# Row maxima that lead the exponentials by 30 steps instead of 40, and an opening that interleaves normalisation, transposes and logits

**Trace summary.** The page is one execution under the profiler, slowest core; times in us unless marked ns, Lnnn a source line. Parts: engine busy times, 40 slices in busy tenths (PEclk is TensorE's granted clock), DMA queues, the critical chain, the costliest instruction groups (busy, mean ns, idle before and its releaser), DMA issues.

```text
span 576.4 us, 11759 instructions
## 1 busy us (share of the span) xinstructions
PE 459.6 (80%) x3606; PEld 294.0 (51%) x3658; DVE 488.9 (85%) x1775; ACT 353.3 (61%) x679; POOL 393.6 (68%) x511
## 2 busy tenths in 40 slices
PE   0380575786799899989999899989999886877875
PEld 0270111433376576666676667656676654434432
DVE  6948698699679989999899989998999986898672
ACT  0236010455576777787877777688877854556871
POOL 9341777777356977598667866698578857777750
PEclk9985655799899999999999999999999999999996
DMA  8966937515431264215621354116421365465661
GB/s 253 360 209 112 210 129 162 149 46 136 122 76 49 58 142 94 65 31 121 123 66 48 85 114 104 51 28 149 111 60 30 92 104 139 121 157 135 179 175 48
DMA packets 71945, 66.89 MB, mean 116 GB/s; under 512 B 9627, under 2 KB 63643, under 8 KB 69787
## 3 DMA queue, kind: packets, MB, share of 16 engines
q1 hardware_dynamic: 67787, 57.74, 40.2%
q0 software_dynamic: 4096, 8.40, 5.5%
HBM read 37.65 MB, written 28.45 MB: 115 GB/s over the span
## 4 chain that ended last, share of the span: by engine, by line
DVE 46%; PE 21%; POOL 14%; issue 9%; DMA 6%; ACT 2%; SPq 1%; DVEq 0%; POOLq 0%
DVE bank L803 16%; POOL sorted_d L558 11%; DVE lin L871 6%; PE bank L1030 6%; DVE glu L867 4%; DMA xall<-xn_d 4%; DVE lin L881 3%; DVE rowmax L803 3%; PE bank L1102 3%; PE bank L992 2%; PE bank L1080 2%; PE bank L1004 2%; PE bank L1090 1%; DVE xall L725 1%; PE bank L963 1%
## 5 line engine op out<-in xcount | busy, mean ns | idle before, releaser
L803 DVE CUSTOM_DVE_ANT_0 bank<-bank,mask 128x512 f32<-128x512 f32 (+3 forms) x512 | 239.8, 512 | 41.2 <-PE bank L992 40.1
L608 ACT ACTIVATE probs<-bank 128x512 f32<-128x512 f32 x320 | 187.6, 603 | 87.7 <-PE bank L973 65.0
L992 PE MATMUL bank<-ks,qs 96*128 96x512 bf16 (+3 forms) x512 | 133.2, 324 | 50.5 <-DVE rowmax L803 29.7
L546 POOL TENSOR_SCALAR lin<-lin,xall 128x128 f32<-128x128 f32 x144 | 90.8, 640 | 76.0 <-DVE lin L871 76.0
L963 PE MATMUL bank<-qs,ks 128*128 128x384 bf16 (+3 forms) x460 | 103.3, 295 | 3.8 <-ACT probs L608 2.2
L992 PEld LDWEIGHTS bank<-ks,qs 96*128 96x128 bf16 x512 | 44.2, 101 | 102.5 <-DVE rowmax L803 66.7
L1030 PE MATMUL bank<-probs,vs 128*16 128x512 f32 (+3 forms) x1024 | 85.2, 453 | 2.3 <-ACT probs L608 0.7
L558 POOL DMA_INDIRECT sorted_d<-xall,index x64 | 64.0, 1001 | 32.7 <-issue 19.1
L803 DVE DVE_READ_ACCUMULATOR2_ANT rowmax<- 128x1 f32 x512 | 71.2, 139 | 0.0
L669 ACT COPY xall<-weights 128x840 f32 x72 | 64.2, 892 | 4.4 <-issue 3.8
L963 PEld LDWEIGHTS bank<-qs,ks 128*128 128x128 bf16 x512 | 47.4, 99 | 34.9 <-issue 4.1
(11 more groups left out here) (157 smaller groups left out, 708.7 us busy)
## 6 DMA issues: line engine op xcount, KB each, us to landing
parts_d<-parts SPq DMA_DIRECT2D x16, 384.0 KB, 4.5
ks<-parts_d SPq DMA_DIRECT2D x96, 64.0 KB
sorted_d<-probs SPq DMA_DIRECT2D x4, 1152.0 KB, 8.5
xs<-sorted_d SPq DMA_DIRECT2D x72, 64.0 KB, 2.5
y_d<-slot SPq DMA_DIRECT2D x72, 64.0 KB, 1.5
xall<-in_x SPq DMA_DIRECT2D x16, 256.0 KB, 4.7
xp<-xnT_d SPq DMA_DIRECT2D x14, 256.0 KB, 2.9
qs<-parts_d SPq DMA_DIRECT2D x16, 192.0 KB
```

Of the source, the lines that this page charges most:

```text
L546: nc.gpsimd.tensor_scalar(lin[:, a % HBUF, at], lin[:, a % HBUF, at], chosen[:, a % WBUF, LIN_B + c:LIN_B + c + 1], None, ALU.add).then_in ...
L608: nc.scalar.activation(dst, src, ACT.Exp, scale=float(DH) ** -0.5).then_inc(exp_done, 1)
L803: ins = v.tensor_tensor_reduce(out=scores, in0=scores, in1=mask[:, S - w:S], scale=1.0, scalar=LEAST, op0=ALU.add, op1=ALU.max, accum_out= ...
L992: ins = nc.tensor.matmul(out[:, col:col + w], qs[par][0:MROW, h, P * qt:P * (qt + 1)], ks[par][0:MROW, h, 0:w], start=True, stop=True, ski ...
```

**Starting point.**

- median of three runs: 575.28 us (574.9 to 576.27)
- the profiled execution: time, span: 578.22 us, 576.4 us
- VectorE (DVE) busy: 488.9 us, 85%
- TensorE (PE) busy: 459.6 us, 80%
- GpSimd (POOL) busy: 393.6 us, 68%
- ScalarE (ACT) busy: 353.3 us, 61%

**Reference program.**

```python
xn = layernorm(x)
Q, K, V = split_heads(xn @ W_KQV.T)          # 16 heads of 8, rope on Q and K
s = softmax(mask(Q @ K.T / sqrt(8))) @ V @ W_O.T
t = xn * rsqrt(mean(xn*xn) + eps) * norm_scale
top_v, top_i = top_k(t @ gate_w + gate_b, 2)
w = softmax(top_v)                           # weights of the two experts
h = swiglu(t @ w1[e] + b1[e]);  y = h @ w2[e] + b2[e]
g = silu(xn + sum over both experts of w * y)
out = x + s * g
```

**Patch.** The row maxima lead the exponentials by `SKEW` = 30 steps, so that ten steps of maxima move from ahead of each stage into it, and the last ten of batch 7 fall in the last stage, which uses four score banks only from step `WIDE` on. In the opening, normalisation, transposes and logits go batch by batch. Batch 0's rope and split stand ahead of routing, with the split on VectorE. Batch 0's stacks are issued ahead of routing, and batch 1's behind the split of the first half of batch 0's maxima. The additions of constants use broadcast tensors, the memsets of the odd stacks wait for the normalised rows, and five matmuls of zeros run ahead of the transposes.

```diff
+SKEW = 30
+WIDE = STEPS - SKEW + 2
...
-CUT_BY_DVE = (2,)
+CUT_BY_DVE = (0, 2)
...
+    for b in range(B):
+        put(-2, 2 * b, "norm", b)
+        put(-2, 2 * b, "T", b)
+        put(-2, 2 * b + 1, "xnT", b)
+        put(-2, 2 * b + 1, "xnout", b)
+        put(-2, 2 * b + 3, "logits", b)
+        put(-2, 24, "xnTout", b)
+    for c in range(2):
+        put(-2, 3 + 2 * c, "Q", (0, c))
+        put(-2, 10 + 2 * c, "rope", (0, c))
+    put(-2, 1, "gate", 0)
+    for name, k in (("sum", 13), ("hi", 14), ("rest", 15), ("mid", 15), ("low", 17), ("parts", 18)):
+        put(-2, k, name, 0)
+    for half in range(2):
+        put(-2, 19, "stack", (0, half))
+    put(-2, 16, "ms", 0)
+    put(-2, 19, "rr", 0)
+    put(-2, 20, "rank", 0)
+    put(-2, 20, "route", 0)
+    put(-2, 22, "rowt", 0)
+    put(-2, 22, "clear", 0)
+    put(-2, 22, "e2", 0)
+    put(0, 2, "pvzero", 0)
+    put(-2, 39, "wload", 0)
...
-        for c in range(2):
-            put(i, q0 + 2 * c, "Q", (b, c))
-        apart = (4, 7, 8, 11, 12) if i >= 0 else (4, 5, 7, 8, 10)
-        for name, k in zip(("sum", "hi", "rest", "mid", "low"), apart):
-            put(i, q0 + k, name, b)
-        put(i, 24 if b == 1 else q0 + 11 if b == 0 else q0 + 15, "parts", b)
-        put(i, 25 if b == 1 else q0 + 12 if b == 0 else q0 + 17, "stack", (b, 0))
-        put(i, 39 if b > 1 else 26 if b == 1 else q0 + 13, "stack", (b, 1))
+        if b > 0:
+            for c in range(2):
+                put(i, q0 + 2 * c, "Q", (b, c))
+                put(i, q0 + 2 * c, "rope", (b, c))
+            apart = (4, 7, 8, 11, 12) if i >= 0 else (4, 5, 7, 8, 10)
+            for name, k in zip(("sum", "hi", "rest", "mid", "low"), apart):
+                put(i, q0 + k, name, b)
+            put(i, 35 if b == 1 else q0 + 15, "parts", b)
+            put(i, 36 if b == 1 else q0 + 17, "stack", (b, 0))
+            put(i, 39 if b > 1 else 37, "stack", (b, 1))
 
         for f in range(2):
-            k = 20 * (f + 1)
+            k = 20 * (f + 1) + STEPS - SKEW
...
-    put(-2, 5, "logits", 0)
-    put(-2, 6, "rank", 0)
-    put(-2, 6, "route", 0)
-    put(-2, 39, "wload", 0)
-    put(-2, 12, "rowt", 0)
-    put(-2, 12, "clear", 0)
-    put(-2, 14, "e2", 0)
...
-        LOGIT_BANK, RANK_BANK = S_BANK
+        T_BANKS, LOGIT_BANK, RANK_BANK = (0, 2, 3), PV_BANK, 1
...
-            return bank[:, k % 4 if b == B - 1 else ST_BANK[k % 2], :]
+            return bank[:, k % 4 if b == B - 1 and k >= WIDE else ST_BANK[k % 2], :]
...
-            for par in range(2):
-                nc.gpsimd.memset(ks[par][:, :, :].bitcast(F32), BF16_ONES).then_inc(stacks_made[par], 1)
-                nc.gpsimd.memset(qs[par][:, :, :].bitcast(F32), 0.0).then_inc(stacks_made[par], 1)
+            nc.gpsimd.memset(ks[0][:, :, :].bitcast(F32), BF16_ONES).then_inc(stacks_made[0], 1)
+            nc.gpsimd.memset(qs[0][:, :, :].bitcast(F32), 0.0).then_inc(stacks_made[0], 1)
...
+                        pool.wait_ge(rows_ready, NT)
+                        nc.gpsimd.memset(ks[1][:, :, :].bitcast(F32), BF16_ONES).then_inc(stacks_made[1], 1)
+                        nc.gpsimd.memset(qs[1][:, :, :].bitcast(F32), 0.0).then_inc(stacks_made[1], 1)
...
-            link(v.tensor_scalar(va[:, :], mv[:, :, 1], EPS, None, ALU.add))
+            dve.wait_ge(consts_made, CONSTS)
+            link(v.tensor_tensor(va[:, :], mv[:, :, 1], eps[:, :].to_broadcast([P, NT]), ALU.add))
...
-                dve.wait_ge(logits_ready, 1)
-                dve.wait_ge(consts_made, CONSTS)
+                dve.wait_ge(logits_ready, B)
...
+                    elif name == "norm":
+                        for t in range(NQ * a, NQ * (a + 1)):
+                            v.tensor_scalar(xall[:, t, :], xall[:, t, :], mv[:, t, 0:1], rs[:, t:t + 1],
+                                            ALU.subtract, ALU.mult).then_inc(rows_ready, 1)
+                    elif name == "gate":
+                        dve.wait_ge(small_in, 16 * SMALL_LOADS)
+                        link(v.tensor_tensor(gate[:, :], gate[:, :], scale[:, :].to_broadcast([P, E]), ALU.mult))
+                        assert n_r[0] == R_GATE
+                    elif name == "ms":
+
+                        link(v.tensor_tensor(rt[:, :], rs[:, :], rs[:, :], ALU.mult))
+                        link(v.tensor_tensor(rt[:, :], rt[:, :], mv[:, :, 1], ALU.mult))
+                        link(v.tensor_tensor(va[:, :], rt[:, :], eps[:, :].to_broadcast([P, NT]), ALU.add))
+                        assert n_r[0] == R_MS
+                    elif name == "rr":
+                        rsqrt(rr[:, :], 2)
+                        assert n_r[0] == R_RR
+                    elif name == "pvzero":
+                        v.memset(bank[:, PV_BANK, :], 0.0).then_inc(pv_zeroed, 1)
...
-                    elif name == "Q":
+                    elif name == "rope":
...
-                if -1 <= i < B - 1:
-                    row_maxima(i + 1, k)
+                if 0 <= i * STEPS + k + SKEW < B * STEPS:
+                    row_maxima(*divmod(i * STEPS + k + SKEW, STEPS))
...
-            for b in range(B):
-                pe.wait_ge(rows_ready, NQ * (b + 1))
-                if b >= 4:
-                    pe.wait_ge(xnT_copied, b - 3)
-                for t in range(NQ):
-                    ins = nc.tensor.transpose(bank[:, b % 4, P * t:P * (t + 1)], xall[:, NQ * b + t, :], ident[:, :])
-                ins.then_inc(xnT_ready, 1)
+            pe.wait_ge(zeroed, 1)
+            pe.wait_ge(r_dve, 1)
+            for n in range(WARM_UP):
+                nc.tensor.matmul(bank[:, T_BANKS[0], :], ident[:, :], zero[:, 0:512], start=True, stop=True)
...
+                if b == 0 and k == 0:
+                    pe.wait_ge(routed, 1)
+
                if b == B - 1 and k in (WIDE + 2, WIDE + 3):
                     pe.wait_ge(max_done, st_units(b, STEPS - 1))
                 else:
-                    atleast(pe, exp_done, st_units(b, k) - (4 if b == B - 1 and k >= 4 else 2))
+                    atleast(pe, exp_done, st_units(b, k) - (4 if b == B - 1 and k >= WIDE + 4 else 2))
...
-                    if name == "logits":
-                        pe.wait_ge(xnT_copied, B)
+                    if name == "T":
+                        pe.wait_ge(rows_ready, NQ * (a + 1))
+                        atleast(pe, xnT_copied, a - 2)
+                        for t in range(NQ):
+                            ins = nc.tensor.transpose(bank[:, T_BANKS[a % 3], P * t:P * (t + 1)], xall[:, NQ * a + t, :], ident[:, :])
+                        ins.then_inc(xnT_ready, 1)
+                    elif name == "logits":
+                        pe.wait_ge(xnT_copied, a + 1)
                         pe.wait_ge(r_dve, R_GATE)
-                        for t in range(NT):
+                        for t in range(NQ * a, NQ * (a + 1)):
                             ins = nc.tensor.matmul(bank[:, LOGIT_BANK, E * t:E * (t + 1)], xnT[:, P * t:P * (t + 1)], gate[:, :],
...
-                if -1 <= i < B - 1:
-                    score_queries_by_keys(i + 1, k)
+                if 0 <= i * STEPS + k + SKEW < B * STEPS:
+                    score_queries_by_keys(*divmod(i * STEPS + k + SKEW, STEPS))
```

More of the change, by code:

```diff
@@ L178 @@
 YBUF = 3
+WARM_UP = 5
 MIX = 7
@@ L255, in build @@
         scale, gate = sb("scale", [P, 1]), sb("gate", [P, E])
+        eps, three_halves = sb("eps", [P, 1]), sb("three_halves", [P, 1])
         gate_b = sb("gate_b", [P, E])
@@ L383, in _ @@
                 sp.dma_start(z_d[q], zero).then_inc(zero_rows, 16)
-            for b in range(B):
[L386 to L390, removed]
             for i, k, events in steps():
                 for name, a in events:
-                    if name == "xv":
+                    if name == "xnout":
+                        sp.wait_ge(rows_ready, NQ * (a + 1))
+                        sp.dma_start(xn_rows[a], xall[:, NQ * a:NQ * (a + 1), :]).then_inc(xn_out, 16)
+                    elif name == "xnTout":
+                        sp.wait_ge(xnT_copied, a + 1)
+                        sp.dma_start(xnT_d[:, a * S:(a + 1) * S], xnT[:, a * S:(a + 1) * S]).then_inc(xnT_out, 16)
+                    elif name == "xv":
                         if a == 0:
@@ L514, in _ @@
             made(nc.gpsimd.memset(onef, 1.0))
+            made(nc.gpsimd.memset(eps[:, :], EPS))
+            made(nc.gpsimd.memset(three_halves[:, :], 1.5))
             assert n_made[0] == CONSTS
-            for par in range(2):
-                nc.gpsimd.memset(ks[par][:, :, :].bitcast(F32), BF16_ONES).then_inc(stacks_made[par], 1)
-                nc.gpsimd.memset(qs[par][:, :, :].bitcast(F32), 0.0).then_inc(stacks_made[par], 1)
+            nc.gpsimd.memset(ks[0][:, :, :].bitcast(F32), BF16_ONES).then_inc(stacks_made[0], 1)
+            nc.gpsimd.memset(qs[0][:, :, :].bitcast(F32), 0.0).then_inc(stacks_made[0], 1)
             for i, k, events in steps():
@@ L581, in _ @@
```

(29 more changed lines are left out.)

**Outcome.** Faster: a run takes 1.4% less time than it did.

The changed kernel takes 568.16 us (median of four runs, 567.04 to 569.88) against 575.09 us for the kernel before in the same comparison. By the medians it is 6.9 us faster. The ratio is 0.9858, with a 95% interval of 0.9818 to 0.9897, which is 5.9 to 10.5 us of 575.09 and holds the 6.9 us. The profiled execution of it took 567.18 us, with a span of 565.3 us. The profiled execution of before, 578.22 us, lies 3 us above its median, so the two traces differ by more than the medians do.

A forecast was written before the change was run, and what follows sets the result against it. Bounds: routing and 64 GpSimd scatters up to about 155 us, then VectorE, near the end the load and mixing chain. Terms: -8 + 5.5 = -2.5 us; with some more hidden at the end, 571.8 us, range 564 to 578.

The forecast's parts named there:

- 8 us gained in the opening: Opening chain: routing ends near 51 us rather than 58.8, scatters keep their length, first expert tile comes about 8 us earlier.
- The addition of eps: Opening chain: the 128x32 addition takes 6.20 us, a like one 0.19; new form and shorter memset queue save about 6 us.
- Start and end of routing: Opening: routing starts near 34.5 us rather than 42 and ends near 51 rather than 58.8.
- The skew's gain: Before batch 0's exponentials: ten steps of maxima, 9.7 us, leave, but only lengthen the wait for the scatters; nothing gained.
- The skew's cost: Last stage: ten steps return; about four hide behind the 5.29 us load, some 5.5 us stay on the path.
- The other side: Routing gains only 3 us, all ten steps lie on the last stage's path: about 582 us; chance of slower 0.20.

**Why the prediction was right, and which term was mis-sized.**

The forecast was 571.8 us (564 to 578), from 8 us gained in the opening and 5.5 us lost in the last stage, with a little taken off that loss. The kernel took 568.16 us, ratio 0.9858 to the kernel before: the right side and inside the range. The gain is 6.9 us by the medians, about twice the 3.5 us forecast, and the smaller loss in the last stage makes up most of the difference.

- **Main cause.** Routing ends 8.9 us earlier (49.90 us instead of 58.81), the 64 scatters on GpSimd follow it without a gap and take as long as ever, and the expert tiles wait for the last one (143.29 us instead of 152.38). With the new opening alone and the lead of 40 the kernel had a ratio of 0.9842, the whole gain; with the lead of 30 alone it had 1.0037; with the scatters of the changed kernel held back by nine memsets, about 9 us, it had 1.0064. The new opening brings batch 0's exponentials forward as well (84.85 us with the lead of 40, 96.96 before). Before, the exponential ahead of the first copy of expert weights had ended at 152.97 us, hardly after the last scatter, so earlier scatters alone would have met that wait; this is argued from the traces, not tried.
- **The addition of eps.** The forecast took about 6 us off for it, as a wait beside GpSimd's memsets. It measured 5.4 us (the addition ends at 14.41 us instead of 19.83). With the old addition and the four memsets put back, the addition took 5.93 us, routing ended at 59.75 us and the kernel had a ratio of 1.0048, so without this pair the new opening gains nothing. With the five matmuls of zeros left out as well, routing ended at 57.33 us, 1.5 us ahead of the kernel before. The form and the memsets were undone together in these runs, but rows of the traces speak for either alone being enough: an addition of eps in the new form took 0.19 us in the midst of a memset (28.27 to 31.78 us), and one in the old form with no memset beside it took 0.18 us. The Trainium skill, "SBUF — State Buffer", section "SBUF: two separate sides", says that VectorE in a two-port mode and GpSimd take a shared port pair as an exclusive lock, the loser blocking. The trace agrees that the addition was blocked beside GpSimd: it ended 0.05 us after the last memset (19.83 and 19.78 us). That it ran in such a mode no row shows.
- **Start and end of routing.** Forecast near 34.5 and 51 us, measured 34.35 and 49.90. Both came close, but in part by luck. The working gives 6 us of the 7.5 us by which routing was to start earlier; the rest was a judgement, and it has no term for the five matmuls of zeros. Without them routing starts at 36.32 us and ends at 51.86. The further microsecond at the end lies inside routing, where the addition of the gate's bias took 0.44 us instead of 1.66. Before, it ran beside batch 0's split on GpSimd, whose last tensor_tensor took from 41.75 to 43.87 us, and it ended at 44.15; after, that split stands on VectorE ahead of routing. That this overlap made it slow is argued, not tried.
- **The skew's gain.** The forecast gave it none in the opening, because the scatters end last. With the lead of 40 put back, batch 0's exponentials start 7.8 us later (84.85 us instead of 77.09) and the first copy of expert weights starts at the same time (143.93 and 144.24 us). This step held.
- **The skew's cost: the step that was mis-sized.** The forecast left 5.5 us of ten steps of maxima on the last stage's path, hiding four steps behind one load. The measured cost is 2.1 us (interval 0.2 to 4.0), the time by which the lead of 30 on the old opening is slower than before. On the new opening the runs show no cost: the ratios are 0.9842 with the lead of 40 and 0.9858 with 30, and their intervals overlap. I had looked at one load of 5.29 us, but VectorE was idle for 22.7 of the last 51.4 us before, in whose trace the chain passes through five such loads. With the lead of 40 on the new opening it was idle for 21.9 of 51.3 us, although that chain passes through only one of them. With the lead of 30 it was idle for 16.6 us on the new opening and 17.2 us on the old. So some 5 to 6 us of the added steps went into VectorE's gaps, which are not those of one load.
- **The sum with measured terms** is -8.9 + 2.1 = -6.8 us, against -6.9 us by the medians. So close a match is finer than its terms: the 8.9 us is from single traces, and the 2.1 us may be 0.2 to 4.0.
- **The other side** (VectorE's added work and the wait for the small loads eat the opening's gain) did not occur: the scaling of the gate ran at 17.10 us between two normalisations, with no wait, and VectorE was ready for routing at 34.33 us.

**What to carry to other kernels.**

When a serial chain on one engine (here 64 scatters) ends later than everything that runs beside it, only its start and its own length count; ten steps taken off a parallel path turn into a longer wait at the same barrier. To price work that is moved into a last stage, add up the idle time of the engine over the whole stage, not only behind the one wait that shows first. And look for short VectorE instructions that end with a GpSimd memset: one addition of 32 elements a partition, 0.19 us of work, took 6.20 us here and held up the whole opening.

**What the runs showed of the hardware.**

- In the kernel before, the addition of eps waited through two memsets, not one: it started at 13.63 us during the third (12.82 to 16.33 us) and ended with the fourth, at 19.83 us. With the old addition and the four memsets put back into the changed kernel it was the same: it started at 13.96 us during the third (12.88 to 16.39 us) and ended at 19.89, 0.05 us after the fourth.
- TensorE starts slowly although its granted clock reads 1.00. Without the five matmuls of zeros ahead of the transposes the changed kernel's first three batches of logits took 1.51, 1.10 and 0.79 us (its chain), and the granted clock was 1.00 until 30 us:

```profile
19.28 1.51 PE bank L1035 x8
...
23.55 1.10 PE bank L1035 x8
...
26.04 0.79 PE bank L1035 x8
```

  The first length is that of a batch's logits at a granted clock of 0.50 in the run with the old addition and the four memsets put back (1.51 us), so it fits 1.2 GHz and the last one 2.4 GHz. The Trainium skill, "TensorE: Matmul & The Clock Gate", Part 1, says that the default state is throttled and that activity releases it; the durations agree with it, and the granted clock of this stretch does not show it. The five matmuls of zeros bring routing forward by 2.0 us in the changed kernel (it ends at 49.90 us with them and at 51.86 without). They cost 2.4 us with the old addition and the four memsets, where routing ends at 59.75 us with them and at 57.33 without. There TensorE stood idle from 18.97 to 22.70 us, the transposes began, and the granted clock was 0.50 from 24 us on.
